# The last seven units of a graph attention layer: all four adjacency parts, then the four attention parts

## The edit

The three engines get a new order for the last seven units. TensorE does the adjacency parts of all four row tiles and then the four attention parts. VectorE does z, message and gates of all four tiles ahead of the first den, and ScalarE the tanh of the gates and the gated messages of all four. The instructions themselves stay the same.

```diff
@@ ScalarE
-            gate_tanh(0)
-            gate_tanh(1)
-            gated_gcn(NB - 1, 0, NB)
             for it in range(IT):
-                if it == IT - 1:
-                    gated_gcn(NB - 1, it, NB + it)
-                if it + 1 < IT - 1:
-                    gated_gcn(NB - 1, it + 1, NB + it + 1)
+                gate_tanh(it)
+                if it >= 1:
+                    gated_gcn(NB - 1, it - 1, NB + it - 1)
+            gated_gcn(NB - 1, IT - 1, NB + IT - 1)
+            for it in range(IT):
                 tanh_mix(NB - 1, it)
-                if it in GCN_BESIDE:
-                    gate_tanh(GCN_BESIDE[it])
                 if it >= 1:
                     tile_normalise(it - 1)
@@ VectorE, tile_steps
-                if it + 1 < IT - 1:
-                    gates_of(it + 1)
                 dve.wait_ge(dve_step, den_set)
...
                 if it >= 1:
                     tile_norm_bias(it - 1)
-                if it in GCN_BESIDE:
-                    gcn_of(GCN_BESIDE[it])
                 residual(NB - 1, it)
@@ VectorE, its caller
-            gcn_of(0)
-            gcn_of(1)
-            gates_of(0)
             for it in range(IT):
-                if it == IT - 1:
-                    gates_of(it)
+                gcn_of(it)
+                if it >= 1:
+                    gates_of(it - 1)
+            gates_of(IT - 1)
+            for it in range(IT):
                 tile_steps(it)
             normalise_last()
@@ TensorE
-            tail_adj(0)
             for it in range(IT):
-                if it + 1 < IT - 1:
-                    tail_adj(it + 1)
-                if it == IT - 1:
-                    tail_adj(it)
+                tail_adj(it)
+            for it in range(IT):
                 for jt in range(JT - TAIL, JT):
                     if it == 0:
                         pe.wait_ge(fh_done, (last * JT + jt) // 2 + 1)
```

More of the change, by code:

```diff
@@ L59 @@
 TAIL = 7
-GCN_BESIDE = {0: 2, 2: 3}
 FSHIFT = 14 * math.log(2.0)
```

## The program it belongs to

```python
type_sum_a = adj_a @ x
type_sum_b = adj_b @ x
attn_a = sigmoid(concatenate([type_sum_a, x], axis=1) @ Wa.T + ba)
attn_b = sigmoid(concatenate([type_sum_b, x], axis=1) @ Wb.T + bb)
h = x @ W_sa
scores = (h @ a_sa[0, :Hd])[:, None] + (h @ a_sa[0, Hd:])[None, :]
e = where(adj_a != 0, exp(-leaky_relu(scores, 0.01)), 0.0)
attn = e / (sum(e, axis=1, keepdims=True) + 1e-05)
x_a = attn @ h
x_b = adj_b @ (x @ W_gcnb) + b_gcnb
gnn = sigmoid(attn_a * x_a + attn_b * x_b)
out = layernorm(x + gnn)
```

## Where the time went without the edit

| | |
|---|---|
| time, median of 3 runs | 181.49 us (181.31 to 181.72) |
| profiled execution's own time | 181.37 us |
| its span in the trace | 179.3 us |
| PE busy | 171.0 us (95%) |
| DVE busy | 144.4 us (81%) |
| ACT busy | 118.4 us (66%) |
| POOL busy | 19.5 us (11%) |
| granted TensorE clock, mean | 0.994 of full speed |

### Its profile

The page is one execution under the profiler, slowest core; times in us unless marked ns, Lnnn a source line. Parts: engine busy times, 40 slices in busy tenths (PEclk is TensorE's granted clock), DMA queues, the critical chain, the costliest instruction groups (busy, mean ns, idle before and its releaser), DMA issues.

```text
span 179.3 us, 4045 instructions
## 1 busy us (share of the span) xinstructions
PE 171.0 (95%) x1462; PEld 139.3 (78%) x1462; DVE 144.4 (81%) x307; ACT 118.4 (66%) x205; POOL 19.5 (11%) x32
## 2 busy tenths in 40 slices
PE   7999999999999999999999999999999999999950
PEld 3445463888888888888888888888888888888840
DVE  1798899899996734978969679799593979999783
ACT  2276946799955629399269793890996859737340
POOL 0032300312122100000210000004000000040211
PEclk9999999999999999999999999999999999999997
DMA  5988680799999974800002000000200000003001
GB/s 150 404 192 146 93 177 24 234 213 211 213 215 202 208 128 122 355 0 2 4 0 117 0 0 0 0 0 0 117 0 4 0 4 2 0 0 122 30 29 59
DMA packets 5646, 16.92 MB, mean 94 GB/s; under 512 B 1264, under 2 KB 2048, under 8 KB 5504
## 3 DMA queue, kind: packets, MB, share of 16 engines
q0 software_dynamic: 2304, 8.39, 25.0%
q1 hardware_dynamic: 3328, 8.34, 13.0%
HBM read 23.01 MB, written 2.11 MB: 140 GB/s over the span
## 4 chain that ended last, share of the span: by engine, by line
PE 79%; DVE 12%; DMA 2%; issue 2%; ACT 2%; POOL 1%; POOLq 0%; DVEq 0%
PE gcn L948 15%; PE gcn L950 15%; PE att L964 15%; PE att L958 15%; PE att L960 15%; DVE r_lo L640 3%; DMA x_t<-in_xT 2%; PE att L881 2%; DVE x_parts L526 2%; ACT x_parts L372 1%; DVE peaks_x L537 1%; PE att L851 1%; DVE w_lo L551 1%; POOL top_x L318 1%; DVE x_t L701 1%
## 5 line engine op out<-in xcount | busy, mean ns | idle before, releaser
L958 PE MATMUL att<-r_hi,f_hi 128*128 128x257 f16 x256 | 61.6, 273 | 0.0
L960 PE MATMUL att<-r_lo,f_hi 128*128 128x256 f16 x256 | 61.5, 272 | 0.0
L948 PE MATMUL gcn<-r_hi,adj 128*128 128x258 f16 x256 | 60.0, 273 | 0.0
L950 PE MATMUL gcn<-r_lo,adj 128*128 128x258 f16 x256 | 59.8, 272 | 0.0
L500 DVE SCALAR_TENSOR_TENSOR f<-f,cap,adj 128x512 f32<-128x512 f32 x64 | 45.0, 746 | 18.0 <-ACT f L353 16.5
L964 PE MATMUL att<-r_hi,f_lo 128*128 128x257 f16 x256 | 44.9, 273 | 0.0
L353 ACT ACTIVATE f<-sl_wide,expo_b 128x512 f32<-128x512 f32 (+1 forms) x64 | 42.5, 714 | 0.7 <-DMA sl_wide<-sl_dram 0.7
L509 DVE TENSOR_TENSOR f_lo<-f,f_hi 128x1024 f16<-128x1024 f32 x32 | 39.0, 1220 | 3.5 <-ACT f_hi L360 2.7
L360 ACT CAST f_hi<-f 128x1024 f16<-128x1024 f32 x32 | 33.1, 1036 | 10.3 <-PE att L964 6.0
L964 PEld LDWEIGHTS att<-r_hi,f_lo 128*128 128x128 f16 x256 | 24.9, 97 | 3.5 <-DVE f_lo L509 0.3
L950 PEld LDWEIGHTS gcn<-r_lo,adj 128*128 128x128 f16 (+1 forms) x256 | 25.0, 98 | 3.3
(11 more groups left out here) (119 smaller groups left out, 144.1 us busy)
## 6 DMA issues: line engine op xcount, KB each, us to landing
adj<-in_adjT POOLq DMA_DIRECT2D x16, 512.0 KB, 7.5
x_r<-in_xrows SPq DMA_DIRECT2D x1, 2048.0 KB, 7.8
out_dram<-x_r SPq DMA_DIRECT2D x3, 512.0 KB, 2.7
x_t<-in_xT SPq DMA_DIRECT2D x2, 512.0 KB, 6.1
sl_wide<-sl_dram SPq DMA_DIRECT2D x1, 768.0 KB, 5.1
x_t<-in_xT SPq DMA_DIRECT2D x1, 640.0 KB, 7.7
w_f<-in_w SPq DMA_DIRECT2D x1, 512.0 KB, 4.9
out_dram<-x_r SPq DMA_DIRECT2D x4, 128.0 KB, 1.8
```

The source lines that it names most:

```text
L948: nc.tensor.matmul(gcn[it][:, 0:GC], a, r_hi[:, jt, G0:RC], start=(jt == 0), stop=False, skip_group_check=True)
L950: return nc.tensor.matmul(gcn[it][:, 0:GC], a, r_lo[:, jt, G0:RC], start=False, stop=(jt == JT - 1), skip_group_check=True)
L958: nc.tensor.matmul(att[it][:, 0:HC], f, r_hi[:, jt, 0:HC], start=(jt == 0), stop=False, skip_group_check=True)
L960: nc.tensor.matmul(att[it][:, 0:D], f, r_lo[:, jt, 0:D], start=False, stop=False, skip_group_check=True)
```

## On the chip

Run time went up by 0.97%.

The changed kernel took 183.38 us (median, 183.06 to 183.85) and the kernel before 181.57 us beside it (181.31 to 181.72). The ratio is 1.0097, with a 95% interval of 1.0081 to 1.0112: 1.8 us slower.

A forecast was written before the change was run, and what follows sets the result against it. The prediction took VectorE's chain of 3.01 us a tile, begun by the first attention sum, to bound the end: dens from 165.84 to 174.87, the last 1.94 us later, so 181.49 + 1.94 = 183.4 us, range 182.9 to 183.8.

The forecast's parts named there:

- The moment of the first sum: Last seven units: with 56 adjacency products of 0.110 us ahead, tile 0's attention sum lets the first den start at 165.84.
- TensorE's end: Last seven units: TensorE still ends near 172.7, with only its 0.3 us wait for f_lo gone.
- The pace: Behind the first attention sum: VectorE's 3.01 us a tile sets the pace, against TensorE's 2.31 us an attention part.
- Messages and gates: VectorE's tiles: taking these out doesn't shorten a tile of 3.01 us, as they lay mostly in the tanh waits.
- The sum: End of the kernel: last den 1.94 us later than 172.93, nothing changed behind it, so 181.49 + 1.94 = 183.4 us.
- The other side: VectorE's tiles lose 0.7 us each and keep TensorE's 2.31 us: 181.3 us; chances: faster 0.02, within 0.2% 0.03.

## Review

### Why the prediction was right

**The cause.** With all four adjacency parts ahead, the first attention sum of the last block is whole 2.90 us later on TensorE (8.64 us after the last seven units begin, where it was 5.74), and VectorE, which needs 3.0 us for each of four tiles one after the other, begins its runs 2.58 us later: the first den starts at 8.68 us by the same clock, where it was 6.10 us. VectorE's chain had 0.65 us of room (the last den at 15.78 us before, less three runs of 3.01 us, less the first den at 6.10 us), so the last den, and with it the end, comes 1.92 us later. The kernel went from 181.57 to 183.38 us. With TensorE's new order alone, and VectorE and ScalarE as they were, it took 183.43 us.

**The moment of the first sum.** It was forecast from product steps of 0.110 us: the first den at 8.69 us after the start of the seven units. Measured: 8.68 us. The step read from the rows is nearer 0.1104 us (28 products in 3.09 us), which is why the forecast has its first attention product 0.02 us later than 56 x 0.110 us gives. The messages and gates of all four tiles were said to be done by then, and they were: VectorE was idle for 0.99 us ahead of the first den.

**TensorE's end.** It was said that TensorE would end a little earlier, as its 0.3 us wait for f_lo goes. The wait went, but this size was too large: it was the idle time of a weight load and had held the product behind it up by 0.18 us only. The last product started 0.19 us earlier. Nothing else in the sum rests on it. With 18 products taken away behind the first sum, TensorE's last product came a further 1.99 us earlier, and the time stayed at 183.36 us: TensorE's end is worth nothing here.

**The pace.** It was said that VectorE's 3.01 us a tile rules over TensorE's 2.31 us once the first sum is late. The dens followed each other at 3.01, 3.01 and 3.00 us without a wait for a sum. With three bn_stats taken out, the run of a tile shrank to about 2.55 us and the kernel to 182.07 us.

**Messages and gates.** It was said that taking them out of the tiles doesn't shorten a tile, since they lay mostly in waits for the tanh. The run of tile 0 took 3.02 us with a message in it (TensorE's new order alone) and 3.01 us without (the whole change); in place of the message stood 0.56 us of idle time. Only the gate of tile 3 lengthened a run: without it the run ahead of the last den took 3.00 us in place of 3.07.

**The sum.** 1.94 us was forecast, and the two traces differ by 1.92 us at the last den. That nothing changes behind it held too: 6.4 us to the end in both. The medians differ by 1.81 us. The two profiled executions differ by 2.48 us, as the one of after reached the seven units 0.58 us later. This arose in the first 11 us, in instructions that the change leaves as they were; why they took longer stays open. Anyone who read the change from the two spans alone would have put it half a microsecond too high.

**The other side.** The way to no loss was a tile run of 2.31 us on VectorE, 0.7 us less than what the row of a tile without any message showed. Nothing like it came: the runs took 3.00 to 3.01 us. The idle time of 0.48 to 0.56 us in front of a residual holds ScalarE's tanh of 0.42 us and the way there and back, and it didn't go away when VectorE had less to do.

**Regimes, and the number of operations.** The Trainium skill, in "Perfetto Trace Analysis", section "Optimization Strategy", says that a kernel can have several regimes in which the most contended engine changes. The trace agrees: over the whole span TensorE is busy for 94% and VectorE for 79%, but from 167 to 177 us it is 6.28 us against 7.52 us of 10. The Trainium skill, in "VectorE: DVE Perf Modes", section "Rules for kernel authors", advises to lower the number of chained VectorE operations, and not that of semaphores. On the number of operations the run without three bn_stats agrees: each one gone, 0.43 us long, brought the last den 0.46 us forward. The messages show where it has no effect: taken out of a wait for ScalarE, they left the run of a tile at 3.01 us. No run here tried fewer semaphores.

### What to carry to other kernels

At the end of a kernel, where a producer feeds a slower consumer tile by tile, the end is the moment of the first tile plus the consumer's run times the number of tiles; work of the producer that the first tile doesn't need belongs behind it, as far as the next tile still comes in time. Before moving work ahead of the first result, work out the room: last start, less the tiles between times the consumer's run, less the first start. Here that was 0.65 us: the first adjacency part moved cost about 0.45 us at the last den and the next its full 1.5 us.

Work that fills an engine's wait for another engine cost nothing where it was. Taking it out left the wait.

### What the runs showed of the hardware

The first group of float32 products, long before the change, took from 1.88 to 2.64 us in the profiled executions of these kernels (one execution of each), with the same instructions. The last seven units began between 157.15 and 157.73 us, so stamps from the start of the span shifted by up to 0.6 us, a third of the effect under study. Why stays open. The distances between the dens, by contrast, agreed within 0.03 us in the changed kernel and the two with products left out (2.99 to 3.02 us).
